# A recurrence's input products dealt out anew between ScalarE and GpSimd, and small work of the first stage moved off GpSimd

## The diff under test

In the recurrence ScalarE makes the products of 24 states instead of 22, two of them in nine of the steps u = 1 to 15 and one in the other six. GpSimd makes those of 40 states in 15 groups of 8 states by 5, 5 or 6 steps, instead of 14 groups of 6 states by 8 steps; a group still follows the own feed of a step, so the fifteenth comes in u = 15, and it is one of 8 states by 6 steps. VectorE's wait for the products of a chunk moves behind the first two decays, ahead of the first feed. In the first stage GpSimd builds 40 diagonals instead of 52 and ScalarE 24 instead of 12, eight of them before the modulation's copies; the bounds of the gates and the "1 +" of the scales move from GpSimd to VectorE behind its last copy of turned columns, with one operation less, and the gating of the four blocks moves behind them. GpSimd makes 4 steps' products of the first chunk in the first stage instead of 5.

```diff
--- before.py
+++ after.py
@@ -23,8 +23,8 @@
 PARTED = [(0, 23 * NB), (23 * NB, 46 * NB), (46 * NB, NS * NB)]
 NPT = len(PARTED)
 NZD = NPT - 1
-NA = 22
-XB_FIRST = 5
+NA = 24
+XB_FIRST = 4
 HEADS = 16
 HD = P // HEADS
 NE0, NX0 = 8, 10
@@ -115,7 +115,7 @@
     PIECES = 2
     PER = NC // PIECES
     PAIR = NBK // PIECES
-    BY_POOL, WIDE = 52, 4
+    BY_POOL, WIDE = 40, 4
     with ExitStack() as ctx:
         sb = lambda name, shape, dt=F32: ctx.enter_context(nc.sbuf_tensor(name, shape, dt))
         sem = lambda name: ctx.enter_context(nc.semaphore(name))
@@ -200,25 +200,11 @@
                                         csum[:, s:s + WIDE].unsqueeze(2).to_broadcast([P, WIDE, P]), ALU.mult)\
                   .then_inc(id_ready, 1)
 
-            SET = 6 + BY_POOL // WIDE
-            gates = mod[:, :, :].rearrange("p l (t r e) -> p (l t) r e", t=2, r=3)[:, :, 2, :]
-            scales = mod[:, :, :].rearrange("p l (m e) -> p (l m) e", e=P)[:, 4:11:3, :]
-            pool.wait_ge(mod_sb, 4)
-            nc.gpsimd.tensor_scalar(scales, scales, 1.0, None, ALU.add).then_inc(id_ready, 1)
-            nc.gpsimd.tensor_scalar(signs, gates, 0.0, 2.0, ALU.is_ge, ALU.mult).then_inc(id_ready, 1)
-            pool.wait_ge(id_ready, SET + 2)
-            nc.gpsimd.tensor_scalar(signs, signs, -1.0, None, ALU.add).then_inc(id_ready, 1)
-            pool.wait_ge(id_ready, SET + 3)
-            nc.gpsimd.tensor_tensor(sizes, signs, gates, ALU.mult).then_inc(id_ready, 1)
-            pool.wait_ge(id_ready, SET + 4)
-            nc.gpsimd.tensor_scalar(sizes, sizes, 0.25, None, ALU.max).then_inc(id_ready, 1)
-            pool.wait_ge(id_ready, SET + 5)
-            nc.gpsimd.tensor_tensor(gates, signs, sizes, ALU.mult).then_inc(id_ready, 1)
             pool.wait_ge(w_in, ALL_W)
             pool.wait_ge(xp_sb, 1)
             for u in range(XB_FIRST):
                 broad_xb(nc, xb, xp, Bm, u).then_inc(scan["xb_ready"], 1)
-            pool.wait_ge(id_ready, SET + 6)
+            pool.wait_ge(id_ready, 6 + BY_POOL // WIDE)
 
         @block.scalar
         def _(act):
@@ -253,16 +239,19 @@
 
             act.wait_ge(c_in, 32)
             A.activation(cth[:, :, :], cT[:, :, :], ACT.Tanh, scale=0.5).then_inc(c_tanh, 1)
+            act.wait_ge(id_ready, 5)
+            act.wait_ge(first_sb, 1)
+            for s in range(BY_POOL, BY_POOL + 8):
+                A.activation(diagC[:, s, :], ident[:, :], ACT.Copy, scale=csum[:, s:s + 1]).then_inc(w_scaled, 1)
             modulation(0)
             modulation(1)
-            act.wait_ge(id_ready, 5)
             root_of_variance(0)
-            for s in range(BY_POOL, BY_POOL + 4):
+            for s in range(BY_POOL + 8, BY_POOL + 12):
                 A.activation(diagC[:, s, :], ident[:, :], ACT.Copy, scale=csum[:, s:s + 1]).then_inc(w_scaled, 1)
             square_sums(0)
             act.wait_ge(w_in, ALL_W)
             root_of_variance(1)
-            for s in range(BY_POOL + 4, NS):
+            for s in range(BY_POOL + 12, NS):
                 A.activation(diagC[:, s, :], ident[:, :], ACT.Copy, scale=csum[:, s:s + 1]).then_inc(w_scaled, 1)
             A.activation(winT[:, :], winT[:, :], ACT.Copy, scale=gn[:, 0:1]).then_inc(w_scaled, 1)
             A.activation(binh[:, :], binc[:, 1:2], ACT.Copy, scale=0.5).then_inc(w_scaled, 1)
@@ -385,12 +374,18 @@
             columns(1)
             refined_beside(rrms[:, piece(1)], mean_square(1), 4, ALONE)
             levelled(1)
-            gated(0)
             columns(2)
-            gated(1)
             columns(3)
-            gated(2)
-            gated(3)
+            dve.wait_ge(mod_sb, 4)
+            gates = mod[:, :, :].rearrange("p l (t r e) -> p (l t) r e", t=2, r=3)[:, :, 2, :]
+            scales = mod[:, :, :].rearrange("p l (m e) -> p (l m) e", e=P)[:, 4:11:3, :]
+            chain.add(v.tensor_scalar(scales, scales, 1.0, None, ALU.add))
+            chain.add(v.tensor_scalar(signs, gates, 0.0, 2.0, ALU.is_ge, ALU.mult))
+            chain(v.scalar_tensor_tensor(sizes, gates, -1.0, gates, ALU.mult, ALU.max))
+            chain(v.tensor_scalar(sizes, sizes, 0.25, None, ALU.max))
+            chain.add(v.scalar_tensor_tensor(gates, signs, -1.0, sizes, ALU.add, ALU.mult))
+            for j in range(NBK):
+                gated(j)
             chain.wait()
             scan["chained"] = chain.n
 
@@ -443,8 +438,9 @@
     x, mod, ones = keep["x"], keep["mod"], keep["ones"]
     A, Bm, Dv, xp, gate = scan["A"], scan["Bm"], scan["Dv"], scan["xp"], scan["gate"]
     hist, diagC, woT, bo = scan["hist"], scan["diagC"], scan["woT"], scan["bo"]
-    GRP_S, GRP_U = 6, U // 2
-    GROUPS = [(u, lo) for u in range(0, U, GRP_U) for lo in range(NA, NS, GRP_S)]
+    GRP_S = 8
+    SPANS = ((0, 5), (5, 10), (10, U))
+    GROUPS = [(u, end, lo) for lo in range(NA, NS, GRP_S) for u, end in SPANS]
     NG = len(GROUPS)
     OWN = PARTED[-1]
     with ExitStack() as ctx:
@@ -511,9 +507,6 @@
                 for u in range(U):
                     if first:
                         dve.wait_ge(xb_ready, u + 1)
-                    elif u == 0:
-                        dve.wait_ge(xb_ready, U + NG * c)
-                        dve.wait_ge(xb_act, NA * c)
                     prev = hist[:, par, u - 1, :] if u else hist[:, 1 - par, U - 1, :]
                     step = c * U + u
 
@@ -533,6 +526,9 @@
 
                     decay(0)
                     decay(1)
+                    if u == 0 and not first:
+                        dve.wait_ge(xb_act, NA * c)
+                        dve.wait_ge(xb_ready, U + NG * c)
                     feed(0)
                     feed(1)
                     decay(2)
@@ -587,7 +583,7 @@
                             else:
                                 if u == 1:
                                     act.wait_ge(xc_ready, c + 1)
-                                for _ in range(2 if u % 2 == 1 and u < U - 1 else 1):
+                                for _ in range(2 if u % 5 not in (0, 3) else 1):
                                     shared_xb(c, par, made)
                                     made += 1
                 assert last or made == NA
@@ -622,10 +618,10 @@
 
             def group(par, k):
 
-                u, lo = GROUPS[k]
-                product(xb[:, par, u:u + GRP_U, lo * NB:(lo + GRP_S) * NB].rearrange("p u (s b) -> p u s b", b=NB),
-                        xc[:, par, u * NB:(u + GRP_U) * NB].rearrange("p (u b) -> p u b", b=NB),
-                        Bm[:, lo:lo + GRP_S], GRP_U, GRP_S)
+                u, end, lo = GROUPS[k]
+                product(xb[:, par, u:end, lo * NB:(lo + GRP_S) * NB].rearrange("p u (s b) -> p u s b", b=NB),
+                        xc[:, par, u * NB:end * NB].rearrange("p (u b) -> p u b", b=NB),
+                        Bm[:, lo:lo + GRP_S], end - u, GRP_S)
 
             def own_feed(c, par, u):
```

## What the kernel has to compute

```python
mod = (_silu(c) @ wmod).reshape(B, 6, 1, -1)
sa, ca, ga, sb, cb, gb = ...                       # shifts, scales, gates
ga = (2 * (ga >= 0) - 1) * jnp.maximum(jnp.abs(ga), 0.25)   # gb alike
h = _layernorm(x) * (1 + ca) + sa

x_sub = h[:, ::2]                                   # then RMS norm with g_norm
xz = einsum('bld,ed->ble', x_sub, w_in) + b_in
x_proj, gate = split(xz, 2, axis=-1)
c_sum = Cm.sum(axis=0)
def step(h, xt):                                    # h: batch x 128 channels x 64 states
    h = tanh(h * A + xt[:, :, None] * Bm)
    y = h @ c_sum + Dv * xt
    return h, y
```

## The kernel as it stood

| what | value |
|---|---|
| time, median of 3 runs (lowest to highest) | 1663.97 us (1663.62 to 1664.14) |
| the profiled execution: its time, its span | 1665.27 us, 1663.5 us |
| granted TensorE clock, mean | 0.919 |
| busy share of the span: PE, DVE, ACT, POOL | 86%, 77%, 61%, 41% |
| from 250 to 300 us, inside the recurrence: DVE, ACT, POOL busy | 49.06, 44.52, 46.35 of 50 us |
| from 0 to 40 us, the first stage's larger part: DVE, POOL busy | 3.64 + 9.96 + 9.72 + 8.74, 6.64 + 8.03 + 2.64 + 9.66 us |

### Its profile

How to read it: one execution, slowest core, us unless ns; L and a number is a source line. 1 busy time by engine, 2 the same in 40 slices (tenths; PEclk the granted TensorE clock), 3 DMA queues, 4 the chain that set the end, 5 groups by cost and what they waited for, 6 DMA issues and landing times. The chain is left out here.

```text
span 1663.5 us, 42010 instructions
## 1 busy us (share of the span) xinstructions
PE 1424.0 (86%) x15026; PEld 971.5 (58%) x15026; DVE 1275.6 (77%) x3368; ACT 1020.7 (61%) x2563; POOL 678.6 (41%) x939
## 2 busy tenths in 40 slices
PE   4288887888895799999999999999999976889990
PEld 2177887777652355555555555555555555568870
DVE  7999999998798556666766666666667667858886
ACT  5688888884233266666666666666666653347660
POOL 6799999993054242222111122212012011472445
PEclk9589998999797899999999999999999985989995
DMA  3500000000000111111111111111111000138952
GB/s 77 146 1 1 0 0 0 0 0 13 2 1 19 18 30 32 32 30 31 29 23 29 32 32 32 30 30 24 26 31 30 8 8 9 62 107 241 256 153 91
DMA packets 150494, 71.35 MB, mean 43 GB/s; under 512 B 95266, under 2 KB 135732, under 8 KB 150324
## 3 DMA queue, kind: packets, MB, share of 16 engines
q1 hardware_dynamic: 143476, 60.42, 16.6%
q0 software_dynamic: 4096, 8.40, 1.6%
q10 hardware_dynamic: 2752, 0.26, 0.1%
HBM read 38.11 MB, written 18.35 MB: 34 GB/s over the span
## 5 line engine op out<-in xcount | busy, mean ns | idle before, releaser
L1608 DVE TENSOR_REDUCE ntop<-score 128x1 f32<-128x512 f32 x512 | 318.2, 684 | 253.9 <-PE score L1487 253.9
L1565 ACT ACTIVATE prob<-score,ntop 128x512 f32<-128x512 f32 x512 | 317.7, 687 | 270.9 <-DVE ntop L1608 270.9
L1523 PE MATMUL turned<-ident,prob 128*128 128x128 f32 x2048 | 268.6, 280 | 1.4 <-DVE probT L1549 1.4
L1487 PE MATMUL score<-ks,qs 64*128 64x512 f32 x1024 | 257.8, 622 | 0.0
L673 PE MATMUL py<-hist,diagC 128*128 128x128 f32 x2048 | 255.5, 292 | 0.0
L673 PEld LDWEIGHTS py<-hist,diagC 128*128 128x128 f32 x2048 | 255.2, 209 | 0.0
L1523 PEld LDWEIGHTS turned<-ident,prob 128*128 128x128 f32 x2048 | 219.0, 141 | 49.5 <-issue 27.4
L1212 POOL TENSOR_TENSOR qr<-rel_q,own_shift 128x256 f32<-128x256 f32 x62 | 36.5, 619 | 404.0 <-PE score L1487 380.2
L1549 ACT COPY probT<-turned 128x512 f32<-128x512 f32 x384 | 198.4, 594 | 1.2 <-PE turned L1523 1.2
L1487 PEld LDWEIGHTS score<-ks,qs 64*128 64x128 f32 x1024 | 89.0, 187 | 169.5 <-issue 169.5
L614 POOL TENSOR_TENSOR xb<-xc,Bm 128x384 f32<-128x384 f32 x210 | 179.0, 855 | 0.0
(11 more groups left out here) (322 smaller groups left out, 1937.9 us busy)
## 6 DMA issues: line engine op xcount, KB each, us to landing
w<-in_ew SPq DMA_DIRECT2D x46, 320.0 KB, 3.6
tb<-in_table SPq DMA_DIRECT2D x64, 127.1 KB
sorted_h<-nought SPq DMA_DIRECT2D x2, 2944.0 KB, 16.9
xs<-sorted_h SPq DMA_DIRECT2D x46, 128.0 KB, 4.1
sorted_y<-ysb SPq DMA_DIRECT2D x46, 128.0 KB, 3.7
ks<-k_sb SPq DMA_DIRECT2D x32, 128.0 KB
key_q<-q_sb SPq DMA_DIRECT2D x248, 8.0 KB
rel_q<-q_sb SPq DMA_DIRECT2D x248, 8.0 KB
```

The costliest lines, as they stand in the source:

```text
L1487: mm(score_ps[r][:, :], qs[p][rows, r % 2, g, :, :, :].rearrange("p w b v -> p (w b v)"), ks[p][rows, :], start=False, stop=True).then_inc ...
L1523: last = nc.tensor.transpose(turned_ps[BANK[e]][:, j * P:(j + 1) * P], prob[G % 2][e][:, j * P:(j + 1) * P], ident[:, :])
L1565: nc.scalar.activation(prob[G % 2][e][:, :], score_ps[r][:, :], ACT.Exp, bias=ntop[:, G % 2, e:e + 1]).then_inc(prob_ready, 1)
L1608: v.tensor_reduce(ntop[:, G % 2, e:e + 1], score_ps[r][:, :], AX.X, ALU.max, negate=True)\
```

## Measured

About level: a run takes 0.27% more time than it did.

The changed kernel takes 1667.08 us (median of 20 runs) beside 1663.76 us for the kernel before on the same chips. The ratio is 1.0027, with a 95% interval from 1.0016 to 1.0038: slower, by about a quarter of a per cent. The profiled execution took 1668.28 us, with a span of 1666.5 us (before: 1663.5) and the same mean granted clock, 0.919.

What follows compares the result with a forecast made beforehand. The prediction took VectorE to set the recurrence's pace, with the chunk border as what counts. It summed 1664.0 + 4.9 (borders) - 2.0 (first stage) = 1666.9 us, range 1662.5 to 1669.5.

Steps and rivals of the forecast that it cites:

- The border term: Chunk borders of the recurrence: GpSimd's fifteenth group delays the first feed, 0.35 us lost at each of 14 borders, 4.9 us.
- The first stage's: First stage: fewer diagonals on GpSimd give back about 2.4 us on VectorE, less an estimated 0.4, which leaves 2.0.
- strongest way to the other side: Borders: GpSimd's last group done in time, the wait (4.9 us, about 1.3 following) goes; 1655.8 us; chance of faster 0.13.
- Inside a chunk, smaller groups buy nothing: Recurrence steps: VectorE sets the pace and GpSimd waits, a step lasts 1.26 us, so smaller GpSimd groups gain nothing.
- The first part: First stage: GpSimd ends diagonals about 3.1 us earlier, so VectorE's slowed operations give back about 2.4 us.
- The 0.4: End of the first stage: VectorE's new bounds and the late gating take back an estimated 0.4 us.

## Review

### Why the forecast of slightly slower held, and which steps missed

The forecast was 1666.9 us, made of +4.9 at the chunk borders and -2.0 in the first stage; measured were 1667.08 us, with a ratio to before of 1.0027 (1.0016 to 1.0038). The border term was right in mechanism and size. The first stage's was right in its larger part, and its total came close because terms that the forecast lacked nearly cancelled. A third term, the first chunk, was left out, and others hid it.

**The main cause: GpSimd's fifteenth group.** The recurrence is paced by VectorE, and at each border VectorE waits for the next chunk's input products. The change hides ScalarE's last product behind two decays, but gives GpSimd fifteen groups where there were fourteen, one after each own feed, so that the last comes behind the own feed of step 15. It can't start before VectorE releases that feed, and it ends after VectorE is ready for the next chunk. The forecast put this at 0.35 us for each of 14 borders, 4.9 us; the later chunks became 316.08 to 320.84 us, 4.76 longer, 0.34 a border. With that one group left out and nothing else altered they took 310.26 us, and the kernel 1655.66 us. With the same 40 states in fourteen groups, ScalarE's 24 states and the wait's new place kept, they took 310.35 us, and the kernel 1652.56 us, a ratio to before of 0.9936 (0.9915 to 0.9957). So the group costs 0.76 us a border, and the change loses only 0.34 because the rest of it saves 0.4. The moved wait fits that (VectorE's idle time in front of its decays fell from 5.1 to 0.7 us in all), but no run tested it by itself. This was also the forecast's strongest way to the other side: with the last group done in time the kernel would take 1655.8 us. The border's part of that was 6.2 us, 1.3 of them not worked out, and 5.82 were measured with the group left out; that the total came so close is chance, as the first chunk went uncounted there too.

**Inside a chunk, smaller groups buy nothing.** That held in the later chunks: a step is 1.26 us with products of 320 or 384 columns beside it, and in the last chunk with none.

**The first stage gave 2.41 us, not 2.0, and by another sum.** The forecast counted 2.4 us for VectorE's work that GpSimd's diagonals slow down, and gave back 0.4 for VectorE's new work at the stage's end. The first part was right: with 40 diagonals instead of 52 GpSimd is done at 14.75 instead of 18.04 us, VectorE's scalings behind that take 0.29 to 0.34 us, where one took 1.01 before, and from the first of its eight scalings to the operations behind the last of them it is 5.72 us instead of 8.13. That is 2.41 less; that the whole stage gave the same number is chance. The 0.4 did not show: VectorE's last gating still waited 0.26 us for ScalarE. Left out were three things. Where GpSimd computed the bounds of the gates before, VectorE's work beside it is now shorter (one small product takes 0.17 us instead of 1.18), and TensorE's first projections start 3.16 us earlier, where the matmuls ahead of them started 2.61 earlier. These projections take 6.66 us instead of 5.27 and give back 1.39. The projections behind them, with no gating between them any more, take 3.70 us instead of 4.35. Together that is 3.16 - 1.39 + 0.65 = 2.42 us.

Why the first projections took longer can be read in part. In the kernel before the first four of the eight matmuls start 0.85 us apart or more, in the change the first seven, and most of the projections behind them, in both, 0.43 us apart. So TensorE stayed longer at half pace; over the five kernels with the new first stage the eight took 6.12 to 6.66 us. That is the factor between TensorE's two clock levels, 1.2 and 2.4 GHz, but the profile gives a granted clock of 1.00 for both stretches, so the reason stays open.

**The step that failed: the first chunk was left out of the sum.** It became 1.88 us longer (29.98 to 31.86). In it VectorE makes the third feed itself, with both inputs from SBUF, while GpSimd makes the second chunk's products. The forecast took it that smaller groups change nothing inside a chunk; that held in the later chunks, where GpSimd makes that feed. Here the feed takes 0.31 us alone and up to 0.98 beside GpSimd's groups, and the steps come out as whole numbers of groups: with groups of 11.85 / 14 = 0.85 us the steps were 1.69 us, two groups; with groups of 11.33 / 15 = 0.755 us four steps were 2.25 us, three groups. With the decay of that part put into PSUM, so that the feed has one input from SBUF, all sixteen feeds took 0.31 us and the first chunk 26.18 us, with the DMA stores beside it unchanged; the kernel took 1660.34 us. With the change's first stage and the recurrence of before the chunk took 30.18 us, and with the change's other parts kept but fourteen groups 30.38 us, so the groups' sizes make up most of the loss. The lengths of steps and groups are read from the rows; that VectorE locks to the groups is the likeliest reading, and only the hold itself was tested. The Trainium skill, "SBUF — State Buffer", section "SBUF: two separate sides", says that a VectorE instruction with two inputs from SBUF and a GpSimd instruction that reads SBUF exclude each other for a whole instruction; by that rule the feed waits and the variant in PSUM does not, and the traces agree (0.98 and 0.31 us).

**Why the total still agreed.** The missed +1.88 was met by the 0.41 more of the first stage and by 1.23 us less behind the recurrence. That last part is code that the change leaves alone; over the six profiled executions it varied from 1268.01 to 1272.46 us, and why was not looked for. So the close total is partly chance, and so is the first stage's 2.41 for 2.0; the border's 4.76 for 4.9 is not.

### What to carry to other kernels

Moving a wait later hides only the producers that end in the time gained: list every producer that the wait covers, and find the last one's earliest end from what releases it, not from how much work its engine has in total. Work dealt out one piece for each step has a last step in which a piece is still free; one piece more turned 5.7 us of gain in the later chunks into 4.8 us of loss here. And when pieces on GpSimd change size, look at VectorE's instructions with two inputs from SBUF that run beside them, also in a chunk that is handled apart from the others.

### What was not expected of the hardware

The hold between VectorE and GpSimd depends on how their lengths fit together: shorter GpSimd instructions (0.755 instead of 0.85 us on average) made VectorE's steps beside them longer, 2.25 instead of 1.69 us for four steps in a row, though GpSimd's whole run of groups became shorter (11.33 instead of 11.85 us). Reading one input from PSUM took the hold away, and GpSimd's run then took 11.00 us, so it costs GpSimd a little too.
